# Weights fetched a stage ahead, gates spread as three short parts, and a state-space input product one unit ahead

### What is the reference?

```python
# block 0: a state-space layer, then a mixture of 4 experts (top 1), beside a second mixture
delta = softplus(xn @ Wd + bd)
B, C  = xn @ WB + bB, xn @ WC + bC                       # 16 states
h_t   = clip(exp(-delta*exp(A)) * h_(t-1) + clip(delta*B) * xn)
flat  = sum_s C_s * h_s + D * xn
moe   = sum_e gate_e * (silu(flat @ up_e + b1_e) @ down_e + b2_e)   # hidden 512
ffn   = sum_e gate_e * gelu(xn @ up_e) @ down_e                     # 16 experts of 64, top 4, and 2 shared
x     = x + layernorm(flat + moe) + ffn
# block 1: attention with relative positions + 8 experts of hidden 512, each of which
#          chooses 256 tokens, and a shared expert
# block 2: a decayed-sum attention + 6 layers of local attention and feed-forward
# block 3: attention with rotary positions + three trees of 16 leaves and their attention
```

### Which lines change?

Weights are no longer loaded in stages of their own but by SyncE in a stage ahead of their use, each in tiles that live across the stages; the first load holds the constants and `x` together. Layer 0 of the local attention's weights comes in during the mixture of block 1. In the two mixtures of block 0 and that of block 1 the gates are split into three bf16 parts, stacked as three times as many rows, and spread by one bf16 product. In the state-space stage the product for B of unit u+1 is issued before the product for C of unit u.

```diff
+class Weights:
+    def __call__(self, name, shape, dt=F32, source=None):
+        tile = self.M.sb(name, shape, dt)
+        self.pairs.append((tile[:], self.W[source or name]))
+        return tile
...
# layer_norm, mlp, ssm_states, choose_tokens and the attention of block 3 each get:
+            @block.sync
+            def _(sp):
+                for to, array in fetch:
+                    sp.dma_start(to, array).then_inc(S.fetched, 16)
+                if fetch:
+                    sp.wait_ge(S.fetched, 16 * len(fetch))
...
+def to_part_rows(nc, K, name, table, rows, short, full=None):
+            def _(pe):
+                pe.wait_ge(S.split, 1)
+                for t in range(TILES):
+                    ins = pe.matmul(turned[0:wide, t // per, cols(t % per, P)],
+                                    split[:, t].rearrange("p k e -> p (k e)"), K.ident16[:],
+                                    start=True, stop=True)
...
+            def _(dve):
+                split_parts(chain, dve, table[:], [split[:, :, i] for i in range(3)], rest[:],
+                            S.split)
+                for q in range(QUARTERS):
+                    dve.wait_ge(S.turned_ready, q + 1)
+                    dve.tensor_copy(short[0:wide, cols(q, QW)], turned[0:wide, q]) \
+                        .then_inc(S.copied, 1)
...
+            def _(act):
+                if full is not None:
+                    for q in range(QUARTERS):
+                        act.wait_ge(S.copied, q + 1)
+                        act.activation(full[0:wide, cols(q, QW)], short[0:wide, cols(q, QW)], ACT.Copy) \
+                            .then_inc(S.widened, 1)
...
# ssm_states, TensorE
+                def input_product(u):
+                    if u >= 2:
+                        pe.wait_ge(S.clipped, u - 1)
+                    pe.matmul(b_ps[:, u % 2], w.wb[:, s:s + 1].to_broadcast([P, P]), ...)
+                def output_product(u):
+                    if u >= 2:
+                        pe.wait_ge(S.hc_ready, u - 1)
+                    pe.matmul(c_ps[:, u % 2], w.wc[:, s:s + 1].to_broadcast([P, P]), ...)
+                input_product(0)
                 for u in range(len(units) + 2):
+                    if u + 1 < len(units):
+                        input_product(u + 1)
                     if u < len(units):
-                        if u >= 2:
-                            pe.wait_ge(S.clipped, u - 1)
-                            pe.wait_ge(S.hc_ready, u - 1)
-                        pe.matmul(b_ps[:, u % 2], ...)
-                        pe.matmul(c_ps[:, u % 2], ...)
+                        output_product(u)
                     if u >= 2:
+                        add_state(u - 2)
...
# gates of the mixtures, here block 0's
-            load(nc, "b0m", [(up[:], W["b0m_up"]), (down[:], W["b0m_down"]), (b1[:], W["b0m_b1"]),
-                             (b2[:], W["b0m_b2"]), (rw[:], W["b0m_router"]), (rb[:], W["b0m_router_b"])])
-                to_rows(nc, K, "b0m", probs, 4, gates)
+                to_part_rows(nc, K, "b0m", probs, 4, short, gates)
-            mlp(nc, K, "b0m", flat, moe, chunks, ACT.Silu, gates, 4, b2[:], add=False)
+            mlp(nc, K, "b0m", flat, moe, chunks, ACT.Silu, gates, 12, b2[:], add=False,
+                select_from=short)
...
# build
-        K = load_constants(nc, M, W)
-        load(nc, "x", [(x[:], W["x"])])
+        x, K = load_constants(nc, M, W)
+        choice, fetch_choice = block1_choice_weights(M, W)
+            layer_norm(nc, K, "n0", x, xn, fetch=fetch_now)
+            block0_attn(nc, K, w, xn, x, fetch_later + fetch_choice)
+            layer_norm(nc, K, "n1", x, xn, fetch=fetch)
+            block1_ffn(nc, K, W, choice, xn, x, fetch)
+            layer_norm(nc, K, "n3", x, xn, fetch=fetch)
+            head_attention(nc, K, w, "b3a", xn, x, relative=False, fetch=fetch_later)
```

More of the change, by code:

```diff
@@ L269, in _ @@
                 dve.wait_ge(S.copied, QUARTERS * (1 if short is None else 2))
+def to_part_rows(nc, K, name, table, rows, short, full=None):
+    with ExitStack() as ctx:
+        M = Memory(nc, ctx)
+        turned = M.ps(f"{name}_turned", [P, QUARTERS, QW])
+        split = M.sb(f"{name}_split", [P, TILES, 3, rows], BF16)
+        rest = M.sb(f"{name}_rest", [P, TILES, rows])
+        per = QW // P
+        wide = 3 * rows
+        with stage(nc, "split", "turned_ready", "copied", "widened", "dve_chain") as (block, S):
+            @block.tensor
+            def _(pe):
[4 more added lines that the diff above has]
+                                    start=True, stop=True)
+                    if t % per == per - 1:
+                        ins.then_inc(S.turned_ready, 1)
+            @block.vector
+            def _(dve):
+                chain = Chain(dve, S.dve_chain)
+                split_parts(chain, dve, table[:], [split[:, :, i] for i in range(3)], rest[:],
[4 more added lines that the diff above has]
+                        .then_inc(S.copied, 1)
+                dve.wait_ge(S.copied, QUARTERS)
+            @block.scalar
+            def _(act):
[4 more added lines that the diff above has]
+                            .then_inc(S.widened, 1)
+                    act.wait_ge(S.widened, QUARTERS)
 def mlp(nc, K, name, src, dst, chunks, func, gates=None, gate_rows=0, out_bias=None, add=True,
-        select_from=None):
+        select_from=None, fetch=()):
     if select_from is None:
@@ L303, in mlp, with _ @@
         with stage(nc, "h_ready", "g_ready", "h_done", "h_scaled", "y_added", "y_ready",
-                   "y_stored") as (block, S):
+                   "y_stored", "fetched") as (block, S):
             def tokens(i):
                 return cols(i, QW)
+            @block.sync
+            def _(sp):
+                for to, array in fetch:
+                    sp.dma_start(to, array).then_inc(S.fetched, 16)
+                if fetch:
+                    sp.wait_ge(S.fetched, 16 * len(fetch))
             @block.tensor
@@ L416, in block0_ffn @@
         pairs = ROUTED0 // 2
[L417 to L421, removed]
+        up, down, rw = w.f_up, w.f_down, w.f_router
+        gates = M.sb("b0f_gates", [3 * ROUTED0, N], BF16)
         with ExitStack() as inner:
@@ L458, in ssm_states, with _ @@
         with stage(nc, "b_ready", "c_ready", "decay_ready", "clipped", "drive_ready", "state_ready",
-                   "peak_read", "hc_ready", "y_added", "dve_chain") as (block, S):
+                   "peak_read", "hc_ready", "y_added", "fetched", "dve_chain") as (block, S):
+            @block.sync
+            def _(sp):
+                for to, array in fetch:
+                    sp.dma_start(to, array).then_inc(S.fetched, 16)
+                if fetch:
+                    sp.wait_ge(S.fetched, 16 * len(fetch))
@@ L572, in _, with block0_weights, block0_attn @@
                 chain(dve.tensor_reduce(peak, peaks[:], AX_X, ALU.max))
-def block0_attn(nc, K, W, xn, x):
+def block0_weights(M, W):
+    first, later = Weights(M, W), Weights(M, W)
+    w = Names(wd=first("b0a_wd", [P, P]), small=first("b0a_small", [P, 5 * STATES + 8]),
+              up=later("b0m_up", [P, 4, 4, P]), down=later("b0m_down", [P, 4, 4, P]),
+              b1=later("b0m_b1", [P, 16]), b2=later("b0m_b2", [12, P]),
+              router=later("b0m_router", [P, 4]), router_b=later("b0m_router_b", [1, 4]),
+              f_up=later("b0f_up", [P, ROUTED0 // 2 + 1, P]),
+              f_down=later("b0f_down", [P, ROUTED0 // 2 + 1, P]),
+              f_router=later("b0f_router", [P, ROUTED0]))
+    return w, first.pairs, later.pairs
+def block0_attn(nc, K, weights, xn, x, fetch):
     with ExitStack() as ctx:
         M = Memory(nc, ctx)
-        wd = M.sb("b0a_wd", [P, P])
-        small = M.sb("b0a_small", [P, 5 * STATES + 8])
+        wd, small = weights.wd, weights.small
         w = Names(wb=small[:, 0:16], wc=small[:, 16:32], bb=small[:, 32:48],
@@ L709, in choose_tokens @@
         M = Memory(nc, ctx)
[L710 to L712 removed]
+        factors, ones, earlier = w.factors, w.ones, w.earlier
         best = M.sb("b1f_best", [P, EXPERTS1])
@@ L724, in choose_tokens @@
         place_ps = M.ps("b1f_place_ps", [P, TILES, EXPERTS1])
-        with stage(nc, "loaded", "compared", "counted", "split", "placed", "dve_chain") as (block, S):
+        with stage(nc, "compared", "counted", "split", "placed", "fetched", "dve_chain") as (block, S):
             @block.sync
             def _(sp):
-                sp.dma_start(factors[:], W["c_factors"]).then_inc(S.loaded, 16)
-                sp.dma_start(ones[:], W["c_ones_short"]).then_inc(S.loaded, 16)
-                sp.dma_start(earlier[:], W["c_earlier"]).then_inc(S.loaded, 16)
+                for to, array in fetch:
+                    sp.dma_start(to, array).then_inc(S.fetched, 16)
+                if fetch:
+                    sp.wait_ge(S.fetched, 16 * len(fetch))
             @block.tensor
             def _(pe):
-                pe.wait_ge(S.loaded, 48)
```

(135 more changed lines are left out.)

132 lines of the change are left out of this document (55 added, 77 removed).

### What did one profiled run look like?

One profiled execution on the slowest core, in us unless ns is written; L12 is line 12 of the kernel. 1 busy time (PEld: TensorE's weight loads), 2 busy tenths in 40 slices (PEclk: granted clock), 3 DMA queues, 4 the chain that ended last, 5 costly groups with the idle time before them and its releaser, 6 DMA issues. The chain is left out here.

```text
span 4666.0 us, 101858 instructions
## 1 busy us (share of the span) xinstructions
PE 3974.8 (85%) x41249; PEld 2095.7 (45%) x41249; DVE 2827.2 (61%) x5103; ACT 2272.8 (49%) x4209; POOL 1358.8 (29%) x645
## 2 busy tenths in 40 slices
PE   5666977889994997399999999999999969998888
PEld 2223433233332343166666666666666642333335
DVE  4774333676673333587777878787787746672225
ACT  2111212677772332176666666667666624652112
POOL 2441000111100000166666666566665500000000
PEclk8887978799996998699999999999999978997889
DMA  0000000666651000123232232322322200000000
GB/s 15 0 0 19 0 11 13 221 202 195 200 191 43 0 0 3 42 69 91 62 90 59 61 91 59 89 64 57 92 59 60 57 17 1 1 1 10 10 10 10
DMA packets 157210, 265.27 MB, mean 57 GB/s; under 512 B 33940, under 2 KB 69075, under 8 KB 154304
## 3 DMA queue, kind: packets, MB, share of 16 engines
q1 hardware_dynamic: 154674, 258.31, 18.8%
q10 hardware_dynamic: 2062, 0.38, 0.0%
HBM read 89.88 MB, written 68.16 MB: 34 GB/s over the span
## 5 line engine op out<-in xcount | busy, mean ns | idle before, releaser
L1987 POOL TENSOR_TENSOR b2f_norm<-b2f_norm,b2f_minus_half 128x16 f32<-128x16 f32 x192 | 554.8, 2907 | 275.8 <-DVE b2f_norm L2330 275.8
L1977 POOL TENSOR_TENSOR b2f_q<-b2f_q,b2f_q_part 128x1024 f32<-128x1024 f32 x96 | 228.0, 2375 | 951.8 <-DVE b2f_q_part L2320 951.8
L1435 ACT ACTIVATE b1a_weights<-b1a_b_ps 128x512 f32<-128x512 f32 x512 | 277.4, 597 | 41.0 <-PE b1a_b_ps L1358 39.3
L1542 DVE TENSOR_REDUCE b1a_tops<-b1a_a_ps 128x1 f32<-128x512 f32 (+3 forms) x512 | 244.6, 501 | 44.9 <-PE b1a_a_ps L1314 43.3
L1521 DVE TENSOR_REDUCE b3a_tops<-b3a_a_ps 128x1 f32<-128x512 f32 (+3 forms) x384 | 194.5, 552 | 107.2 <-PE b3a_a_ps L1314 104.4
L2329 DVE TENSOR_REDUCE b2f_norm<-xn 128x16 f32<-128x1024 f32 x192 | 234.2, 1220 | 11.9 <-ACT xn L2212 4.8
L2221 ACT ACTIVATE b2f_prob<-b2f_odd_ps,b2f_bias,b2f_norm 128x64 f32<-128x64 f32 x768 | 232.0, 446 | 10.9 <-DVE b2f_bias L2346 10.0
L2221 ACT ACTIVATE b2f_prob<-b2f_even_ps,b2f_bias,b2f_norm 128x64 f32<-128x64 f32 x768 | 231.9, 450 | 2.3 <-DVE b2f_bias L2346 2.3
L1247 POOL TENSOR_SCALAR b1a_k_op<-b1a_k_op,b1a_extra 128x1024 bf16<-128x1024 bf16 x32 | 90.6, 2843 | 485.8 <-ACT b1a_k_op L1456 485.8
L2271 ACT ACTIVATE b2f_v_rows<-b2f_q_ps 128x1024 f32<-128x1024 f32 x96 | 98.2, 1023 | 268.5 <-PE b2f_q_ps L2049 147.3
L1980 POOL TENSOR_TENSOR b2f_k<-b2f_k,b2f_k_part 128x1024 f32<-128x1024 f32 x96 | 227.5, 2370 | 0.8 <-DVE b2f_k_part L2320 0.8
(11 more groups left out here) (498 smaller groups left out, 8940.4 us busy)
## 6 DMA issues: line engine op xcount, KB each, us to landing
b2f_values<-b2f_v_rows SPq DMA_DIRECT2D x1534, 64.0 KB
position_scratch<-b1a_e_sb SPq DMA_DIRECT2D x128, 512.0 KB, 3.0
b1a_band<-position_scratch SPq DMA_DIRECT2D x128, 384.0 KB, 3.9
b2f_wqkv<-in_b2f_wqkv SPq DMA_DIRECT2D x6, 1536.0 KB, 6.5
b2f_turn<-in_c_rotary SPq DMA_DIRECT2D x6, 1024.0 KB, 8.2
b2f_wo<-in_b2f_wo SPq DMA_DIRECT2D x6, 512.0 KB, 9.4
b1f_up<-in_b1f_up SPq DMA_DIRECT2D x1, 2304.0 KB
b1f_down<-in_b1f_down SPq DMA_DIRECT2D x1, 2304.0 KB
```

Of the source, the lines that this page charges most:

```text
L1435: act.activation(weights[:, s % P_RING, c, lo:QW], b_room(s, c)[:, lo:QW], ACT.Exp).then_inc(S.exps_ready, 1)
L1542: ins = dve.tensor_reduce(out, src, AX_X, ALU.max)
L1977: pool.tensor_tensor(G.q[:, g % 2], G.q[:, g % 2], G.q_part[:], ALU.add) \
L1987: pool.tensor_tensor(part, part, G.minus_half[:, 0:HEADS], ALU.pow) \
```

### How long did it take before?

| | |
|---|---|
| median of 3 runs | 4672.54 us (4663.15 to 4678.39) |
| profiled execution's own time | 4667.78 us |
| its span | 4666.0 us |
| TensorE busy | 3974.8 us (85%) |
| VectorE busy | 2827.2 us (61%) |
| ScalarE busy | 2272.8 us (49%) |
| GpSimd busy | 1358.8 us (29%) |

### What was predicted before the run?

The prediction put all three parts on the path because barriers divide the kernel into stages: 75 (state-space) + 78 (weights) + 57 (gates) = 210 us off 4672.5 us, forecast 4460 us, between 4415 and 4505.

### Did it help?

The kernel now needs 5.3% less time.

| | before | after |
|---|---|---|
| median | 4668.3 us (4663.15 to 4678.39, 4 runs) | 4421.81 us (4417.82 to 4422.12, 4 runs) |
| ratio | | 0.9468 (95% interval 0.9449 to 0.9486) |
| profiled execution, its span | 4667.78 us, 4666.0 us | 4417.82 us, 4415.9 us |

A forecast was written before the change was run, and what follows sets the result against it.

The forecast's parts named there:

- The state-space stage was counted at 75 us: State-space stage: with the input product one unit ahead VectorE sets the pace, gaining 75 of its 90 us idle.
- a clock that would stay low: State-space stage: at half clock a unit's three fp32 products take about 5.1 us against VectorE's 3.8, losing part of the gain.
- The lead of a whole unit: State-space stage: the input product issued one unit ahead waits only for an earlier unit's clipped factor, so VectorE no longer waits.
- The loads were counted at 78 us: Weight loads across the kernel: waits around them, less barriers and the flag's read, go away, about 78 us in sum.
- 16 us for block 1's load: Big load of block 1: of the 23 us around it only TensorE works, 6.8 us; less the barriers, 16 us saved.
- 9 for the mixture's: Load of the mixture's weights: 13.9 us without any engine's work; less barriers and the flag's read, 9 us saved.
- 8 for the first layer of the local attention: Before the local attention's first product: a wait of 14.3 us, of which some 8 go.
- some ten others, about 45 us: Smaller loads elsewhere: waits of 2 to 7 us each before some ten others, about 45 us together.
- The gates were counted at 57 us: Three mixtures: bf16 gate products save 26, 23 and 11 us, 60 us, less 3 for the splitting and copies.
- That the transfers would cost nothing beside the computation: Stages that now hold the weight transfers: each is longer than its transfers.
- The feared way to the other side: State-space stage stays at 336 us at half clock, later stages lose other gains: 4680 us; within 0.3% 0.02, slower 0.02.

### Why the prediction held, and where its sizes were off

The kernel took 4421.8 us where 4460 us were forecast, inside the range of 4415 to 4505 us but only 7 us above its lower end: 246.5 us were gained and 210 us counted. No single cause carries the result. Three savings, each on the path, lie in different stages. Taken back one at a time, the stages that only load weights cost 94.2 us, the wait of TensorE in the state-space stage 89.4 us, and the gate products in fp32 57.9 us. The prediction had all three and the engine that bounds each; two of its three terms were too small.

- **The state-space stage was counted at 75 us and gave 92.7.** This is the first term that was too small. The mechanism was right: in each of 64 units the product for B stood behind VectorE's last result of the unit before last (the prediction has the unit before), which it doesn't use, so that VectorE waited 90.4 us for TensorE. After the change that wait is 3.5 us, and VectorE is busy 233 of 241 us. With the stage's TensorE loop as before and all else changed, the kernel took 4505.6 us against 4416.2 us on the same chip, and the stage 332.9 us. In the old kernel, moving that one wait behind the product gave 88.1 us by itself. The size was off because the prediction took 15 us away for a clock that would stay low: at half clock a unit's three products take 5.1 us against VectorE's 3.8 us. But the granted clock of the stage, its mean over stretches at the full and at the half level, rose from 0.85 to 0.98, so such units hardly occur. TensorE still waits for VectorE in nearly every unit, but 50.9 us in all, ahead of the product for C, in place of 103.7 us ahead of the product for B.
- **The clock was not the cause either.** With the old waits and one product computed twice, the clock was 0.98 as well, and the stage still took 326.9 us, 6 us less than with the old waits alone. The Trainium skill ("TensorE: Matmul & The Clock Gate", Part 1) has the throttled state as the default, which activity lifts; these two kernels agree, 0.85 with TensorE busy 224 of 334 us and 0.98 with 236 of 329.
- **The lead of a whole unit, which the prediction gave as the reason, isn't needed.** With the products in the old order and the wait alone moved, the kernel took 4416.2 us and the stage 241.2 us, 1.8 us more than the stage with the lead.
- **The loads were counted at 78 us; put back into stages of their own they cost 94.2 us, and the stretches that held them are about 101 us shorter after the change.** The terms read from single gaps were near: 16 us for block 1's load (16.7 measured), 9 for the mixture's (7.0 with the load put back; 5.5 between the two traces, as the read of the flag behind the stage took 3.6 us longer to let the engines go on), 8 for the first layer of the local attention (8.5 between the traces). The second term that was too small is that of "some ten others, about 45 us": they came to some 58 us with the loads put back and 71 us between the traces, and those ahead of block 3's three trees alone to 25 us. Counting the gaps also leaves out what follows them: with the loads put back, the router products behind block 1's load took 7.3 us at a granted clock of 0.50, and without them 6.2 us at 0.62.
- **The gates were counted at 57 us and cost 57.9 us when put back into fp32.** The three stages are bound by TensorE (busy over 99% of each before), so the 0.73 us saved in each of 80 products, 58.4 us, is saved time.
- **That the transfers would cost nothing beside the computation held where it was tested.** The state-space stage takes 239.4 us with 3.5 MB arriving in it and 239.4 us without, block 1's mlp 270.6 and 271.9 us. Whether the local attention, 1815.1 to 1821.4 us in three kernels with load stages and 1820.2 to 1830.6 us in five without, pays some 5 us is open.
- **The feared way to the other side, a clock that falls to its half level, a state-space stage that stays at 336 us and slower stages behind it, did not come.** The granted clock of the whole kernel rose from 0.910 to 0.926, and no later stage lost what the earlier ones gained.

### What carries over to other kernels?

Where two engines take turns, list for each instruction the results that it really needs, and put every other wait behind it: one wait ahead of two products cost about 92 us in a stage of 332 us, while the lead of a unit was worth 2 us and the clock 6. In a kernel of many stages with barriers, an alternating pair, a load that nothing overlaps and a product in a costlier type each save their full stretch in the stage that they bound, and here the savings add (241.5 us singly, 237.2 together). Sum the small loads from the trace one by one instead of giving them a common estimate, and add the slower products right behind them.

### What had not been expected of the hardware

More work made the stage no slower: with the old waits and 64 products more in the state-space stage TensorE was busy 236 us in place of 224, the granted clock rose from 0.85 to 0.98, and the stage was 6 us shorter. So the low clock of a stage in which TensorE waits for another engine need not stay when its work changes. Here it rose both when the waits fell (0.98 in the kernel after) and when they stayed and TensorE had more to do, and 15 us set aside for a low clock were not needed.
